# Second token group's sums and the first choice moved ahead of the fused group's factor products and scans, and two token tiles picked ahead of the second slots

**Trace summary.** How to read it: one execution, slowest core, us unless ns; L and a number is a source line. 1 busy time by engine, 2 the same in 40 slices (tenths; PEclk the granted TensorE clock), 3 DMA queues, 4 the chain that set the end, 5 groups by cost and what they waited for, 6 DMA issues and landing times.

```text
span 156.3 us, 2922 instructions
## 1 busy us (share of the span) xinstructions
PE 146.9 (94%) x974; PEld 138.0 (88%) x974; DVE 102.8 (66%) x317; ACT 80.5 (51%) x197; POOL 66.9 (43%) x74
## 2 busy tenths in 40 slices
PE   7999999999899898999899999999999999999950
PEld 6559999988798777999799999998999999999940
DVE  0057993669739788961698669469486694885710
ACT  4224665625260996674067465546683656737100
POOL 6002255564508030547358075272481761504361
PEclk9999999999999999999999999999999999999997
DMA  5999970089941564001117888778768888600422
GB/s 164 417 426 427 402 240 1 2 282 377 383 151 34 176 217 133 0 2 44 56 9 210 249 226 290 235 156 303 256 150 261 248 271 253 132 3 0 49 25 24
DMA packets 18242, 28.47 MB, mean 182 GB/s; under 512 B 1213, under 2 KB 14855, under 8 KB 17849
## 3 DMA queue, kind: packets, MB, share of 16 engines
q1 hardware_dynamic: 15769, 25.50, 47.0%
q0 software_dynamic: 2464, 2.86, 10.6%
HBM read 24.22 MB, written 4.14 MB: 181 GB/s over the span
## 4 chain that ended last, share of the span: by engine, by line
PE 74%; DVE 10%; DMA 7%; issue 4%; POOL 1%; POOLq 1%; ACT 0%; DVEq 0%
PE ps L1369 20%; PE ps L1404 10%; PE ps L1298 8%; PE ps L1315 5%; PE ps L1227 5%; DMA h_t<-w 5%; PE ps L1406 4%; PE ps L1179 4%; DVE first_t L918 2%; PE ps L1199 2%; PE ps L1414 2%; DMA rows_in<-xrows,src_row 2%; PE ps L1381 2%; PE ps L1217 2%; PE ps L1188 1%
## 5 line engine op out<-in xcount | busy, mean ns | idle before, releaser
L579 POOL DMA_INDIRECT out_rows<-out_s,dst_row x16 | 23.8, 1489 | 38.9 <-ACT out_s L755 32.5
L731 ACT ACTIVATE first_t<-ps,b_cur 128x186 f32<-128x186 f32 x64 | 23.0, 413 | 23.3 <-PE ps L1369 22.2
L1404 PE MATMUL ps<-hid_hl,split 128*128 128x372 f32 x96 | 29.0, 369 | 0.0
L1406 PE MATMUL ps<-hid_hl,split 128*128 128x186 f32 x96 | 23.8, 248 | 0.0
L1369 PE MATMUL ps<-first_t,patch_t 128*128 128x186 f32 x128 | 21.7, 322 | 0.2 <-DVE first_t L1026 0.2
L1039 DVE CAST hid_hl<-first_t 128x372 fp32r<-128x372 f32 x28 | 10.7, 382 | 16.0 <-ACT first_t L731 15.9
L1369 PEld LDWEIGHTS ps<-first_t,patch_t 128*128 128x128 f32 x128 | 20.1, 189 | 0.5 <-issue 0.5
L1406 PEld LDWEIGHTS ps<-hid_hl,split 128*128 128x128 f32 x96 | 18.3, 191 | 0.0
L564 POOL DMA_INDIRECT rows_in<-xrows,src_row x14 | 15.5, 1107 | 6.5 <-issue 4.0
L604 ACT ACTIVATE split<-patch_t 128x512 fp32r<-128x512 f32 (+2 forms) x28 | 14.3, 578 | 7.5 <-DMA patch_t<-patches 5.6
L1404 PEld LDWEIGHTS ps<-hid_hl,split 128*128 128x128 f32 x96 | 18.0, 188 | 0.0
(11 more groups left out here) (180 smaller groups left out, 273.8 us busy)
## 6 DMA issues: line engine op xcount, KB each, us to landing
patch_t<-w SPq DMA_DIRECT2D x8, 1024.0 KB, 5.4
att<-w SPq DMA_DIRECT2D x3, 1024.0 KB, 5.9
h_t<-w SPq DMA_DIRECT2D x3, 1024.0 KB, 7.6
w_even<-w SPq DMA_DIRECT2D x2, 1024.0 KB, 17.2
att<-attn SPq DMA_DIRECT2D x1, 1281.0 KB, 8.6
patch_t<-patches SPq DMA_DIRECT2D x1, 1188.0 KB, 13.3
patch_t<-patches SPq DMA_DIRECT2D x1, 1080.0 KB, 10.7
first_t<-first SPq DMA_DIRECT2D x1, 978.0 KB, 6.2
```

Of the source, the lines that this page charges most:

```text
L579: pool.indirect_dma_start(out=out[:, :], out_offset=bass.IndirectOffsetOnAxis(ap=dst_row[0:SIZES[s], c:c + 1], axis=0), in_=out_s[q][0:SIZ ...
L731: ins = act.activation(hid[:, f, :], bank(UP_BANKS[pair])[:, (f % 2) * SL:(f % 2 + 1) * SL], ACT.Gelu, bias=b1_cur[q][:, f:f + 1])
L1404: pe.matmul(dst[:, 0:2 * SL], w2_h[q][:, f, cols], hid_hl[:, f].rearrange("p a s -> p (a s)"), start=f == 0, stop=False)
L1406: ins = pe.matmul(dst[:, 0:SL], w2_l[q][:, f, cols], hid_hl[:, f, 0], start=False, stop=f == KF - 1)
```

**Old kernel.**

- median of 3 runs: 158.14 us (158.03 to 159.06)
- profiled execution, its own time: 158.16 us
- its span: 156.3 us
- TensorE matmul (PE) busy: 146.9 us, 94%
- VectorE (DVE) busy: 102.8 us, 66%
- ScalarE (ACT) busy: 80.5 us, 51%
- GpSimd (POOL) busy: 66.9 us, 43%
- granted TensorE clock, mean: 0.994

**Reference program.**

```python
h = concat([cls, patches @ W.T + b]) + pos_enc
x = layernorm(h)                               # attention
Z = cumsum(x) / counts
a_b, c_b = (x @ Wq.T) @ V_b, cumsum((x @ Wk.T) @ W_b)
a_t, c_t, z_t = (x @ Wq.T) @ V_t, cumsum((x @ Wk.T) @ W_t), Z @ X_t
h += ((a_b*c_b @ U_b.T + alpha * a_t*z_t*c_t @ U_t.T) / counts + bias) @ Wo.T
x = layernorm(h)                               # experts
gates = softmax(x @ w_router + b_router); topv, topi = top_k(gates, 2)
pos = place of the row in its expert's queue, in order of rows
buf[e, pos] = x[row] where pos < 185
out = gelu(buf @ w1 + b1) @ w2 + b2            # per expert
h += weighted mean of out over the row's two experts
```

**Patch.** TensorE's list, VectorE's list and the split of `pick` into three parts are changed. C's transposes stand ahead of B's `a` products; `norm2` of B stands ahead of C's `z` and `zc`; `slots 0` stands ahead of C's `a`. `norm2 A` writes slot 3 instead of 0, C's units and `norm2 C` slot 0 instead of 3. On VectorE `rstd2 A` and `choose 0` come before `sums C`, and `prod C` behind `count 0`; `below` comes before `place 2`. The picks take tiles 0 and 1, 2 to 5, and 6 to 9 instead of 0 to 2, 3 to 5, and 6 to 9, and the first stands ahead of `slots 1`. The two filler matmuls stand ahead of `slots 2` instead of `slots 1`.

```diff
--- before.py
+++ after.py
@@ -26,7 +26,8 @@
 GROUPS = [(0, 3), (3, 3), (6, 2), (8, 2)]
 HEADS = [(0, 3), (3, 3), (6, 4)]
 HELD = 1
-BRIDGES = {('slots', 1): 2}
+PICKS = [range(2), range(2, 6), range(6, NT)]
+BRIDGES = {('slots', 2): 2}
 WARM_UP = 6
 CHOICES = [(0, 3), (3, 3), (6, 4)]
 ENDS = [0] + [-(-(t0 + n) * TT // T) for t0, n in HEADS[:2]] + [B]
@@ -299,18 +300,19 @@
         A, B_, C, E = range(len(GROUPS))
         UNITS = [("proj", A, 0), ("mac", 0, 2), ("uw", 0, 1), ("norm1", A, 0), ("proj", B_, 3), ("uw2", 0, 1),
                  ("norm1", B_, 3), ("xn_t", A, 1), ("proj", C, 2), ("a", A, 0), ("norm1", C, 1), ("xn_t", B_, 3),
-                 ("zc", A, 2), ("zc", B_, 3), ("a", B_, 2), ("xn_t", C, 1), ("norm2", A, 0), ("z", C, 3), ("zc", C, 3),
-                 ("a", C, 1), ("norm2", B_, 2), ("slots", 0, 0), ("norm2", C, 3), ("norm2", E, 1), ("slots", 1, 0),
-                 ("pick", 0, 2), ("pick", 1, 2), ("slots", 2, 1), ("pick", 2, 2)]
+                 ("zc", A, 2), ("zc", B_, 3), ("xn_t", C, 1), ("a", B_, 2), ("norm2", A, 3), ("norm2", B_, 2),
+                 ("z", C, 0), ("zc", C, 0), ("slots", 0, 3), ("a", C, 1), ("norm2", C, 0), ("norm2", E, 1), ("pick", 0, 2),
+                 ("slots", 1, 3),
+                 ("pick", 1, 2), ("slots", 2, 1), ("pick", 2, 2)]
         PLACE = {(kind, n): u for u, (kind, n) in enumerate(unit[:2] for unit in UNITS if unit[0] != "pick")}
         PICK_SLOT = 2
 
 
         DVE_ORDER = [("proj", A), ("uw", 0), ("proj", B_), ("stats1", B_), ("xn_low", A), ("rstd1", B_), ("proj", C),
-                     ("stats1", C), ("xn_low", B_), ("rstd1", C), ("sums", A), ("sums", B_), ("prod", A), ("xn_low", C),
-                     ("prod", B_), ("sums", C), ("rstd2", A), ("choose", 0), ("prod", C), ("place", 0), ("count", 0),
+                     ("stats1", C), ("xn_low", B_), ("rstd1", C), ("sums", A), ("sums", B_), ("xn_low", C), ("prod", A),
+                     ("prod", B_), ("rstd2", A), ("choose", 0), ("sums", C), ("place", 0), ("count", 0), ("prod", C),
                      ("rstd2", B_), ("choose", 1), ("rstd2", C),
-                     ("place", 1), ("rstd2", E), ("choose", 2), ("place", 2), ("below", 0), ("count", 1), ("count", 2)]
+                     ("place", 1), ("rstd2", E), ("choose", 2), ("below", 0), ("place", 2), ("count", 1), ("count", 2)]
         ACT_ORDER = [("mac", 0), ("root1", A), ("norm1", A), ("uw2", 0), ("m_high", 0), ("xn_high", A), ("root1", B_),
                      ("norm1", B_), ("xn_high", B_), ("root1", C), ("norm1", C), ("xn_high", C), ("keep2", A),
                      ("squares2", A), ("root2", A), ("keep2", B_),
@@ -1162,12 +1164,11 @@
 
             def pick(g):
 
-                t0, c = CHOICES[g]
-                if g < len(CHOICES) - 1:
-                    pick_tiles(range(t0, t0 + c), range(KD))
+                if g < len(PICKS) - 1:
+                    pick_tiles(PICKS[g], range(KD))
                     return
                 for k in range(KD):
-                    pick_tiles(range(t0, t0 + c), [k]).then_inc(picked, 1)
+                    pick_tiles(PICKS[g], [k]).then_inc(picked, 1)
 
             def pick_tiles(tiles, halves):
                 for t in tiles:
```

**Predicted.** The prediction took TensorE as nearly full, so the time moves with the last pick's start: 0.85 us for C's late rows plus 0.2 us for the second placing, about 1.0 us more, gives 159.1 us, range 157.3 to 160.3 us.

**Effect.** New time over old: 1.0087, so slower.

Over six runs each the changed kernel took 159.57 us (median, 158.99 to 161.47) and the kernel before 158.08 us (157.69 to 159.06). The ratio is 1.0087, with a 95% interval of 1.006 to 1.0114. So the change makes the kernel slower, by about 1.4 us (0.0087 x 158.08).

The account below looks back on a forecast made before the run.

Parts of the forecast that it names:

- The first choice comes earlier and closes its gap: On VectorE, ahead of TensorE's first slots: choice ready near 49.3 us instead of 51.1 us, closing the 0.59 us gap.
- A's logits start about 1 us sooner: On VectorE: A's logits no longer stand behind C's second scan, which ended at 47.54, so start about 1 us sooner.
- two gaps on TensorE: TensorE's short gaps, both ended by VectorE: 0.59 us ahead of the first slots, 0.70 us ahead of the last pick.
- C's scans end later: On VectorE: C's two scans of 1.08 us start behind the first choice and end near 51.5 us.
- C's rows start 0.85 us late: On TensorE: C's matmuls wait for C's product, ending near 53.2 us, and start near 53.3 us instead of 52.42.
- The sum: Whole kernel: 0.85 + 0.2, about 1.0 us more, since the experts follow the last pick one for one.
- The second placing, behind the first pick, holds E's logits for 0.2 us: On VectorE: the second placing, now behind the first pick, stands ahead of E's logits and costs about 0.2 us more.
- The early pick releases nothing: On TensorE: the early pick of two tiles fills the engine but releases nothing; no size given.
- The other side: C's product arrives while TensorE still has work, both gaps vanish, 156.8 us; chance of faster by over 1%: 0.07.

**Why the prediction was right, and where its sizes were off.**

The prediction was 159.1 us, slower by about 1.0 us, within a range of 157.3 to 160.3 us; 159.57 us was measured, slower by about 1.4 us. The main cause of the slowdown is that VectorE's product of the last head, C, comes late: it ended at 53.46 us instead of 51.64 us, and C's rows on TensorE waited 1.20 us for it. On VectorE this product now stands behind the first expert choice, C's two scans and the first placing. Squares, roots, the third choice and the last pick follow C's and E's rows. Three runs show it. When C's rows were multiplied from A's product instead (other results, the same amount of work), so that they did not wait for C's, the last pick came 0.96 us earlier and the time went from 0.87% to 0.31% above the kernel before. With VectorE's order alone changed, on TensorE's old order, the kernel took 159.70 us, 0.91% more. With the new placing of the picks alone it took 158.03 us, ratio 0.9996 (0.9965 to 1.0027).

**The first choice comes earlier and closes its gap: right.** It was forecast near 49.3 us and was ready at 48.93 us, 2.2 us earlier than before (51.14). A's logits, forecast to lose their slowdown beside GpSimd, took 0.51 us instead of 1.34 us. Closing the gap could have won something, as in the kernel before the first choice was on the chain that ended last, with TensorE busy from there to the last slots.

**A's logits start about 1 us sooner, because the second scan is out of their way: right in size, by half of its reason.** Counted from A's factor products they started 0.88 us sooner (16.24 against 17.12 us). With VectorE's order alone changed it was only 0.42 us, as VectorE then waited for ScalarE's root of A. The other half came from TensorE, which reached A's rows at 40.23 us instead of 40.73 us: its wait of 0.45 us for A's product was gone. The prediction counted two gaps on TensorE, of 0.59 and 0.70 us, and not this third one; that its 1 us came true is partly luck.

**C's scans end later, because they stand behind the first choice: right in time, but only part of the reason.** Forecast 51.5 us, measured 51.16 us, against 47.54 us before. TensorE's new order makes the factor product that the second scan reads 2.6 us later too (ready at 49.04 us instead of 46.43 us). So even with the choice behind the scans they could not have ended before about 50.1 us (an estimate: 49.04 us and one scan of 1.08 us); standing behind the choice added the last 1.0 us. The two delays run side by side: with VectorE's order alone changed the scans ended at 51.78 us, with the factor product early. The kernel before had slack here: GpSimd's product was done at 48.81 us, VectorE's product began only at 51.06 us, and its end at 51.64 us was 0.78 us ahead of C's matmuls. The change used up all of it.

**C's rows start 0.85 us late: a term that was too small.** It measured 1.20 us (1.25 us counted from A's factor products). The sum went from GpSimd's product straight to VectorE's, ending near 53.2 us, and left out that the first placing stands between the scans and that product. One of its one-hot tiles, a TENSOR_SCALAR, ran beside GpSimd's product and took 1,146 ns where the other two took 303 and 318 ns, so VectorE's product ended at 53.46 us. When that product was put ahead of the placing and the count, C's rows came 0.43 us earlier, only 0.82 us later than in the kernel before, close to the 0.85 us forecast. So this is the missing piece. The time of that run, 159.41 us and 0.71% above the kernel before (0.36% to 1.06%), is too uncertain to show it. The Trainium skill, "SBUF — State Buffer", section "Who interferes with whom", says that VectorE and GpSimd share a port pair, that `tensor_scalar` can run in a mode that takes it, and that the second one to issue then waits in full. The trace agrees: GpSimd's product ran from 51.35 to 52.51 us, and the held tile ended just behind it.

**The second placing, behind the first pick, holds E's logits for 0.2 us: right in kind, too small.** With the new picks alone E's `rstd2` started 0.37 us later (58.28 against 57.91) and the last pick 0.31 us. VectorE had waited 0.50 us for the second slots, behind a pick of two tiles that takes 1.53 us. In the whole change ScalarE had E's root ready at 59.16 us and `rstd2` started at 59.54 us, 0.38 us later; before, it started 0.04 us after the root (57.91 against 57.87).

**The early pick releases nothing: right, but it is not free.** It fills TensorE while VectorE works, and it keeps the second slots, and so the second placing, behind it: it is on the chain that ended last. The last pick waits 0.70 us for its one-hot tiles in every kernel here.

**The sum.** 0.85 + 0.2 = 1.0 us was forecast; in the traces the last pick is 1.64 us late, counted from A's factor products: 1.25 us for C's rows, and 0.39 us for the rest, of which the placing is about 0.34 us (0.38 - 0.04). The experts follow one for one: against a second trace of the kernel before, without a late load, the span is 1.6 us longer.

**The other side** would have needed C's product to arrive while TensorE still had work. TensorE had none: after C's `a` products it was idle for 0.65 us until the scans ended, and after C's first sums for another 1.20 us.

Not settled: how much time TensorE's new order (B's rows ahead of C's factor products) costs without VectorE's; it was not tried by itself. VectorE's order alone is enough for the whole slowdown, but that does not show that TensorE's order alone would cost nothing.

**What to carry to other kernels.**

Before a step is moved ahead on one engine, follow the step that it displaces to the wait that ends last; here an early choice won a gap of 0.59 us and pushed back a product behind two scans and a GpSimd operation, whose rows then waited 1.20 us. Where two engines' orders change together, ask for each what it would hold back alone: here both delayed the same scans, and only one of the two delays was seen. When a sum follows such a path, take every instruction that stands in the engine's own order between its terms, and at the length it has beside a busy GpSimd (1,146 ns against 303 to 318 ns here). Compare traces from a point that no change touches: the starts of two traces here lay 1.2 us apart, almost as much as the effect.

**What the runs showed of the hardware.**

- Nearly the same waits left TensorE's clock alone in one trace and not in another. With the sums and the choice moved alone, one trace had a mean granted clock of 0.83 and 0.75 in the two stretches from 52 to 60 us, and within them 0.50 (1.2 GHz) from 54.7 to 58 us, after TensorE had been idle 0.64 us and then 1.19 us; up to 53.5 us and from 59 us on it was 1.00 (2.4 GHz). The whole change, with waits of 0.65 and 1.20 us at the same place, kept 1.00 there. Which of the two an execution gets was not found out.
- A VectorE instruction that writes a one-hot tile of 128x186 took 303 to 318 ns, and 1,146 ns when it ran into GpSimd's product of 1.16 us; it ended about 0.1 us after that product.
- One 1 MB load landed after 7.55 us in one execution of the kernel before and after 5.4 us in another. It held ScalarE for 1.33 us and, by the second trace, moved every later expert by about 0.7 us (118.65 against 117.95 us for the start of the next one).
